# Shared experts computed in the route stage, router weights and input loaded in the first stage

### Which function is being tuned?

```python
def _L1_ffn_ref(x, w_router, corr_bias, gate_w, up_w, down_w, sh_gate_w, sh_up_w, sh_down_w):
    H, M, E, TOPK, G, TOPK_G, SH = 256, 176, 32, 6, 8, 4, 2
    ...
    logits = xf @ w_router
    scores = jax.nn.sigmoid(logits)
    sfc = scores + corr_bias
    # best 4 of 8 groups by the sum of their two best, then the best 6 of those experts
    ...
    topk_w = jnp.take_along_axis(scores, topk_idx, axis=1)
    combine = jnp.zeros((T, E), dtype=x.dtype).at[jnp.arange(T)[:, None], topk_idx].add(topk_w)
    ...
    routed = jnp.einsum('te,eth->th', combine, eo)
    shared = jax.nn.silu(xf @ sh_gate_w) * (xf @ sh_up_w) @ sh_down_w
    return (routed + shared).reshape(b, s, h)

x = x + 0.5 * _L0_ffn_ref(_layernorm(x), ...)     # weights held as 4-bit codes with scales
x = x + _L0_attn_ref(_layernorm(x), ...)
x = x + 0.5 * _L0_ffn_ref(_layernorm(x), ...)
x = x + 0.5 * _L1_ffn_ref(_layernorm(x), ...)
x = x + _L1_attn_ref(_layernorm(x), ...)
x = x + 0.5 * _L1_ffn_ref(_layernorm(x), ...)
```

### What was edited?

The eight turns of the shared experts (two for each chunk) leave the plan and the experts stage, and run in the route stage, in between the steps of choosing. Their operations are those of the experts stage (gate_up, down_head, down_tail, gates, h_high_part, product, h_low_part; bodies left out below), but they use buffers, semaphores and banks of their own, are not weighted by GpSimd, and are added to x in route. The logits are transposed ahead of the first shared product. The weights are turned back after the fourth shared turn, through two banks. The router's weights are loaded and split once, in the first stage; x is loaded there in four chunks from ScalarE's queue, ahead of its other work.

```diff
@@ -100,7 +100,7 @@
-        stored, x_in, values_done = k.sems("dq_stored"), k.sem("x_in_dq"), k.sem("values_done_dq")
+        stored, x_in, values_done = k.sems("dq_stored"), k.sems("x_in_dq", NCH), k.sem("values_done_dq")
...
@@ -139,13 +141,11 @@
-                    if u == 0:
-                        sp.dma_start(k.x[:], x_t).then_inc(x_in, 16)
-                        sp.dma_start(k.ident[:], ident).then_inc(x_in, 16)
             @block.tensor
             def _(pe):
                 def sum_mean(c):
+                    pe.wait_ge(x_in[c], 16)
...
-                pe.wait_ge(x_in, 32)
...
             @block.scalar
             def _(act):
+                for c in range(NCH):
+                    act.dma_start(k.x[:, :, chunk(c)], x_t[:, :, chunk(c)]).then_inc(x_in[c], 16)
+                act.dma_start(k.ident[:], ident).then_inc(ident_in, 16)
+                act.dma_start(router_raw[:], router).then_inc(router_in, 16)
                 nc.scalar.preload_act_table(ACT.Sqrt)
...
                 def make_diag(c):
+                    if c == 0:
+                        dve.wait_ge(ident_in, 16)
...
                 take_bits(0)
+                take_bits(1)
                 centre(0)
-                take_bits(1)
                 take_values(0)
...
+                dve.wait_ge(router_in, 16)
+                nc.vector.tensor_copy(k.router_high[:], router_raw[:]).then_inc(router_split, 1)
+                dve.wait_ge(router_split, 1)
+                nc.vector.tensor_tensor(k.router_low[:], router_raw[:], k.router_high[:].bitcast(F32), ALU.subtract
+                                        ).then_inc(router_split, 1)
...
+        return eng.value_load(k.plan[0:1, c + PAIRS_AT:c + PAIRS_AT + 1], min_val=TOPK, max_val=NE)
...
@@ -897,7 +908,7 @@
-def route(nc, k, tag, w_router, bias, plan_consts, w_rows):
+def route_and_shared(nc, k, tag, bias, plan_consts, w_rows, w_split):
...
@@ -911,17 +922,20 @@
-        shared_rows = sb("shared_rows", [EX - NE, NCH * CH])
+        gu = [sb(f"gu_sh{j}", [P, 2, KT, P], F32R) for j in range(3)]
+        dn = [sb(f"dn_sh{i}", [P, 2, HID], F32R) for i in range(2)]
+        acted, prod = [sb(f"acted_sh{i}", [P, CH]) for i in range(2)], [sb(f"prod_sh{i}", [P, CH]) for i in range(2)]
+        h_high, h_low, h_tail = sb("h_high_sh", [P, CH], F32R), sb("h_low_sh", [P, CH], F32R), sb("h_tail_sh", [P, CH], F32R)
...
+        SHARED_TURNS = NCH * (EX - NE)
+        y, gate, up, tails = [k.bank[0], k.bank[1]], k.bank[5], k.bank[6], k.bank[7]
+        GT, UT = slice(0, TAIL), slice(HALF, HALF + TAIL)
+        back_bank = [k.bank[2], k.bank[3]]
...
         with block:
             @block.sync
             def _(sp):
-                sp.dma_start(w_raw[:], w_router).then_inc(w_in, 16)
                 sp.dma_start(bias_row[:], bias.to_broadcast([P, NE])).then_inc(bias_in, 16)
                 sp.dma_start(consts[:], plan_consts).then_inc(bias_in, 16)
-                sp.wait_ge(ones_done, R + 1)
+
+                def gate_up_piece(j, i):
+                    wait_after(sp, gu_done[j], i)
+                    sp.dma_start(gu[j][:].rearrange("p i k z -> p i (k z)").bitcast(F32), w_split[NE + i % 2, j]
+                                 ).then_inc(gu_in[j], 16)
+
+                def down_piece(part, i):
+                    wait_after(sp, down_done[part], i)
+                    sp.dma_start(dn[part][:].bitcast(F32), w_split[NE + i % 2, 3 + part]).then_inc(dn_in[part], 16)
+
+                for j in range(3):
+                    gate_up_piece(j, 0)
+                for i in range(SHARED_TURNS):
+                    more = i + 1 < SHARED_TURNS
+                    if more:
+                        gate_up_piece(0, i + 1)
+                        gate_up_piece(1, i + 1)
+                    down_piece(0, i)
+                    if more:
+                        gate_up_piece(2, i + 1)
+                    down_piece(1, i)
                 sp.wait_ge(rows_out, NCH * R + NCH)
-                sp.dma_start(w_rows[0:NE], row_out[:]).then_inc(rows_stored, 16)
-                sp.wait_ge(rows_stored, 32 * R + 32)
+                sp.dma_start(w_rows, row_out[:]).then_inc(rows_stored, 16)
+                sp.wait_ge(rows_stored, 16 * R + 16)
 
             @block.tensor
             def _(pe):
-                pe.wait_ge(w_ready, 2 * R + 2)
...
@@ -967,37 +1012,121 @@
+                def gate_up(i, tiles=(0, 1, 2)):
+                    cols = chunk(i // 2)
+                    for j, out, freed in ((0, gate, acted_done[0]), (1, up, prod_done[0]), (2, tails, prod_done[1])):
+                        if j not in tiles:
+                            continue
+                        m = P if j < 2 else HALF + TAIL
+                        pe.wait_ge(gu_in[j], 16 * nth(i + 1))
+                        wait_after(pe, freed, i)
...
+                        last.then_inc(gu_done[j], 1)
+
+                def down_head(i):
+                    pe.wait_ge(dn_in[0], 16 * nth(i + 1))
+                    pe.wait_ge(h_split[0], nth(i + 1))
+                    if i % 2 == 0 and i:
+                        pe.wait_ge(y_added, NCH * R + i // 2)
...
+                    last.then_inc(down_done[0], 1)
+
+                def down_tail(i):
+                    pe.wait_ge(dn_in[1], 16 * nth(i + 1))
+                    pe.wait_ge(h_split[1], nth(i + 1))
...
+                    last.then_inc(down_done[1], 1)
+
+                def shared_turn(i):
+                    more = i + 1 < SHARED_TURNS
+                    if more:
+                        gate_up(i + 1, (0, 1))
+                    down_head(i)
+                    if more:
+                        gate_up(i + 1, (2,))
+                    down_tail(i)
+
                 for c in range(NCH):
                     pe.wait_ge(tanh_done, NCH * R + c + 1)
                     for t in range(4 * c, 4 * c + 4):
                         last = nc.tensor.transpose(turn_bank[:, t * NE:(t + 1) * NE], half_tanh[:, t * P:(t + 1) * P],
                                                    k.ident[0:NE, 0:NE])
                 last.then_inc(turned, 1)
+                gate_up(0)
+                for i in range(4):
+                    shared_turn(i)
                 pe.wait_ge(weight_done, R + 1)
                 for c in range(NCH):
+                    if c >= 2:
+                        pe.wait_ge(rows_out, NCH * R + c - 1)
                     for t in range(4 * c, 4 * c + 4):
-                        last = nc.tensor.transpose(logit_bank[c][0:NE, t % 4 * P:t % 4 * P + P], weight[:, t, 0:NE], k.ident[:])
+                        last = nc.tensor.transpose(back_bank[c % 2][0:NE, t % 4 * P:t % 4 * P + P], weight[:, t, 0:NE], k.ident[:])
                     last.then_inc(back, 1)
-
-
+                shared_turn(4)
+                shared_turn(5)
                 pe.wait_ge(placed, R + 1)
                 nc.tensor.matmul(turn_bank[0:EX, 0:NCH], before, active[:], start=True, stop=True)
                 nc.tensor.matmul(turn_bank[0:EX, NCH:2 * NCH], ones, active[:], start=True, stop=True
                                  ).then_inc(listed, 1)
+                shared_turn(6)
                 pe.wait_ge(one_hot, R + 1)
                 nc.tensor.matmul(turn_bank[0:1, 0:NCH * EX], number, at_place[:].rearrange("e c j -> e (c j)"),
                                  start=True, stop=True).then_inc(listed, 1)
+                shared_turn(7)
 
             @block.scalar
             def _(act):
-                nc.scalar.preload_act_table(ACT.Tanh)
+                nc.scalar.preload_act_table(ACT.Silu)
+
...
+                def shared_turn(i):
+                    gates(i, 0)
+                    if i:
+                        h_high_part(i - 1, 1)
+                    h_high_part(i, 0)
+                    gates(i, 1)
+
                 for c in range(NCH):
                     act.wait_ge(logits_done, NCH * R + c + 1)
                     nc.scalar.activation(half_tanh[:, chunk(c)], logit_bank[c][0:NE, :], ACT.Tanh, scale=0.5
                                          ).then_inc(tanh_done, 1)
+                act.wait_ge(cleared, R + 1)
+                for i in range(5):
+                    shared_turn(i)
                 for c in range(NCH):
                     act.wait_ge(back, NCH * R + c + 1)
-                    nc.scalar.activation(row_out[:, c], logit_bank[c][0:NE, :], ACT.Copy).then_inc(rows_out, 1)
+                    nc.scalar.activation(row_out[:, c], back_bank[c % 2][0:NE, :], ACT.Copy).then_inc(rows_out, 1)
+                shared_turn(5)
+                shared_turn(6)
+                shared_turn(7)
+                h_high_part(SHARED_TURNS - 1, 1)
 
             @block.vector
             def _(dve):
...
@@ -1011,37 +1140,75 @@
...
+                def add_chunk(c):
+                    dve.wait_ge(down_done[1], nth(2 * c + 2))
+                    for kt in range(KT):
+                        x = k.x[:, kt, chunk(c)]
```

(141 more changed lines are left out.)

27 lines of the change are left out of this document (11 added, 16 removed).

### What does the profiler show before the change?

How to read it: one execution, slowest core, us unless ns; L and a number is a source line. 1 busy time by engine, 2 the same in 40 slices (tenths; PEclk the granted TensorE clock), 3 DMA queues, 4 the chain that set the end, 5 groups by cost and what they waited for, 6 DMA issues and landing times. The chain is left out here.

```text
span 3078.3 us, 48334 instructions
## 1 busy us (share of the span) xinstructions
PE 2733.8 (89%) x13056; PEld 2185.4 (71%) x13056; DVE 1788.3 (58%) x2671; ACT 1507.8 (49%) x3107; POOL 778.5 (25%) x639
## 2 busy tenths in 40 slices
PE   3799978989897999589999889989899897699998
PEld 2588757778775888367787568768677685478776
DVE  6345557778684455545555447657476575555554
ACT  2444357667674444233333266666656664233333
POOL 3500023222224200033433231211312211243333
PEclk7899989999998999699999889999999998799999
DMA  4345411101011355067777411111211110477777
GB/s 161 120 156 189 140 44 34 32 27 36 27 37 53 126 192 192 13 215 240 241 241 243 126 58 33 50 41 31 58 34 41 48 34 5 144 242 244 238 244 228
DMA packets 208260, 358.56 MB, mean 116 GB/s; under 512 B 23436, under 2 KB 52620, under 8 KB 207756
## 3 DMA queue, kind: packets, MB, share of 16 engines
q1 hardware_dynamic: 206032, 351.63, 36.3%
q10 hardware_dynamic: 2176, 6.29, 0.5%
HBM read 298.56 MB, written 59.28 MB: 116 GB/s over the span
## 5 line engine op out<-in xcount | busy, mean ns | idle before, releaser
L754 POOL TENSOR_TENSOR acted_f<-acted_f,w_all_f 128x512 f32<-128x512 f32 x254 | 329.0, 1295 | 600.4 <-ACT acted_f L831 586.7
L1534 ACT ACTIVATE probs_a<-probs_a,minus_peak_a 128x256 f32<-128x256 f32 (+1 forms) x512 | 239.2, 470 | 31.9 <-DVE minus_peak_a L1682 31.9
L1262 POOL TENSOR_TENSOR wi_low_a<-w_in_a,wi_high_a 128x256 fp32r<-128x256 f32 (+1 forms) x98 | 98.7, 1008 | 531.2 <-ACT wi_high_a L1503 531.2
L625 DVE TENSOR_TENSOR prod_f<-acted_f,banks 128x512 f32<-128x512 f32 x128 | 87.9, 687 | 236.0 <-ACT acted_f L592 236.0
L870 DVE TENSOR_TENSOR h_tail_f<-prod_f,h_tail_f 48x512 fp32r<-48x512 f32 x127 | 167.2, 1317 | 98.6 <-ACT h_tail_f L839 98.6
L837 ACT ACTIVATE h_high_f<-prod_f 128x512 fp32r<-128x512 f32 x127 | 80.3, 632 | 274.7 <-DVE prod_f L860 267.1
L1262 POOL TENSOR_TENSOR wo_low_a<-w_out_a,wo_high_a 128x256 fp32r<-128x256 f32 x128 | 120.8, 944 | 351.4 <-ACT wo_high_a L1508 351.4
L775 PE MATMUL banks<-xn_low_f,gu_f 128*128 128x512 f32 x508 | 199.5, 393 | 0.0
L774 PE MATMUL banks<-xn_high_f,gu_f 128*128 128x512 f32 x508 | 199.3, 392 | 0.1
L776 PE MATMUL banks<-xn_high_f,gu_f 128*128 128x512 f32 x508 | 197.9, 390 | 0.0
L862 DVE TENSOR_TENSOR prod_f<-acted_f,banks 48x512 f32<-48x512 f32 x127 | 87.8, 692 | 181.3 <-POOL acted_f L754 181.1
(11 more groups left out here) (300 smaller groups left out, 7914.7 us busy)
## 6 DMA issues: line engine op xcount, KB each, us to landing
gu_f<-expert_split SPq DMA_DIRECT2D x381, 256.0 KB, 3.1
dn_f<-expert_split SPq DMA_DIRECT2D x254, 256.0 KB, 3.6
expert_split<-ex_split_f SPq DMA_DIRECT2D x96, 512.0 KB, 3.0
w_all_f<-combine_rows SPq DMA_DIRECT2D x127, 256.0 KB, 3.8
ex_raw_f<-in_ffn_raw SPq DMA_DIRECT2D x96, 256.0 KB, 3.4
w_out_a<-in_attn_o SPq DMA_DIRECT2D x128, 128.0 KB, 2.1
w_qk_a<-in_attn_qk SPq DMA_DIRECT2D x64, 256.0 KB, 2.6
w_in_a<-in_attn_q SPq DMA_DIRECT2D x66, 128.0 KB, 2.0
```

Of the source, the lines that this page charges most:

```text
L754: nc.gpsimd.tensor_tensor(acted[i][z].unsqueeze(1), acted[i][z].unsqueeze(1), w_all[z, bass.ds(n & 1, 1)], ALU.mult).then_inc(weighted[i], 1)
L1262: nc.gpsimd.tensor_tensor(low, raw, high.bitcast(F32), ALU.subtract).then_inc(done, 1)
L1534: last = nc.scalar.activation(row, row, ACT.Exp, bias=minus_peak[b][:, i, s:s + 1], accum_out=total[b][:, i, s:s + 1])
```

### What were the times without the change?

| what | us |
|---|---|
| median of 3 executions | 3080.9 (3075.16 to 3085.66) |
| the profiled execution | 3080.06, its span 3078.3 |
| TensorE busy, of the span | 2733.8 |
| VectorE busy, of the span | 1788.3 |
| second route stage, start of its first load to the cast of the plan | 2600.14 to 2642.5 |
| first expert matmul after it | 2647.88 |
| 2617 to 2640 (route): TensorE / VectorE busy, granted clock | 3.99 / 19.23, 0.50 |
| 2660 to 3070 (experts): TensorE / VectorE busy, granted clock | 404.58 / 216.97, 1.00 |
| 0 to 14.2 (first stage): VectorE busy, GB/s moved | 2.14, 259 |
| 22 to 40 and 40 to 60 (first stage): VectorE busy | 14.13 of 18, 17.64 of 20 |
| expert turns in both passes (down tails recorded) | 127, of which 16 shared |

### Did it help?

The edit saved 1.3% of the run time.

The changed kernel takes 3043.4 us (median of 4, 3036.0 to 3050.7) beside 3083.3 us for the kernel before (3075.2 to 3086.9): a ratio of 0.9874, interval 0.9842 to 0.9906. The profiled execution after is the fastest of its four, 3036.03 us with a span of 3034.2.

What follows compares the result with a forecast made beforehand. TensorE was taken to bound the expert loop and VectorE the route stage. Saving 51 and adding 34 nets 17 a pass, 34 for two; with 6 from the first stage, 3080.9 becomes 3041, forecast as 3045 us, range 3032 to 3062.

Steps and rivals of the forecast that it cites:

- allowance of 4 for missed stalls: Whole kernel: the sum of 3041 us was raised to 3045, as missed stalls were held likelier than gains.
- Removed from the loop: Expert loop, bound by TensorE: 8 shared turns fewer per pass at 6.40 us each, 51.2 us saved.
- The route stage: Route, whose end VectorE sets: 43 - 4 + 27 + 5 + 6 = 77 us, 34 more a pass.
- VectorE's own time: Route: three operations of 0.69 and a tail low part of 1.36, 3.4 us a turn, 27 for eight.
- The waits: Route: some 6 us for reloaded weights, chunk sums, and the weights' return behind the tail of turn 3.
- The head: Start of route: without the router's load and split, logit matmuls begin some 3.5 us sooner, giving back about 4.
- The first stage: Kernel start: x chunks asked for first and second bits moved into VectorE's 11.56 us gap take back 6 us.
- The strongest way to slower: Route: short waits keep TensorE at half clock, turns 12.8 us, stage about 120, end near 3127; chance of slower 0.03.

### Why was the prediction right?

The forecast was 3045 us (3032 to 3062) with 0.93 on faster; 3043.4 us was measured, against 3083.3 before. The saving of 39.8 us is that of the forecast's sum, 40, before its allowance of 4 for missed stalls. The mechanism was in the main as forecast; that the sum fits so closely is in part luck, as two of its terms were off by 4 to 5 us a pass in opposite directions.

**The main cause** is that 16 shared expert turns (8 a pass) left a loop in which TensorE is full and went under a chain of VectorE operations in the route stage, during which TensorE had been busy 13 of 48 us. With the same turns in the same stage but behind the plan, so that nothing overlaps, the kernel took 3081.6 us (0.9985 of before); with them under choosing, 3043.4. The stage took 100.0 us up to the first expert matmul in the one and 80.8 in the other, with equal busy time on TensorE and VectorE. Without the move, with the earlier loads alone, the kernel took 3070.6 us, so the overlapped turns gave 27 of the 40 us; put behind the plan they cost 11.

**Removed from the loop: 8 x 6.40 = 51.2 us a pass.** The loops shortened by 51.0 and 51.8 us. TensorE sets the loop and its turns are equal, so this term could be read from the distance between two turns.

**The route stage, 43 us forecast to become 77.** It was 42.4 us up to the plan, and in the second pass it became 75.6 up to the last addition to x (2574.8 to 2650.4), 74.0 in the first; up to the first expert matmul it grew by 31.9 and 33.0, forecast 34. Two terms within it were mis-sized, in opposite directions.

- *VectorE's own time, 3.4 us a turn, was too high.* The tail's low part (the tail is the last 48 of an expert's 176 channels) was priced at 1.36 us from the expert loop and took 0.69 in route, so a turn costs 2.75 us there, 22 for eight and not 27. In the loop it runs while GpSimd weights the next activations (the operation from 2685.63, GpSimd from 2685.15 to 2686.45); in route GpSimd is silent. With GpSimd given needless multiplications during the first two thirds of route, the same operation took 1.72, 1.63 and 0.69 us beside them and 0.69 behind them, and the kernel took 3090.7 in the one execution of it. The Trainium skill, page "SBUF — State Buffer", section "Who interferes with whom", says that a VectorE instruction with two SBUF inputs contends with a GpSimd instruction that reads SBUF, and one with at most one such input outside the two-port modes does not; the trace agrees in the main: 0.69 us became 1.4 to 1.8 for most operations with two SBUF inputs, 0.7 to 1.1 for four that ran beside GpSimd too, and the products that read PSUM stayed at 0.69.
- *The waits, put at some 6 us, were too low.* VectorE idled 13.3 us between its first choosing step and the stage's end, the longest of them 3.79 us after the weights, and 1.5 to 2.0 before each of the four additions to x. About 3.5 us of waits in the old chain disappeared (the reductions over the weight rows and two steps of the plan no longer wait), which leaves some 10 us more than before. The forecast named the return behind the tail of turn 3, and missed what the clock adds: TensorE had idled 4.97 us before that tail and the granted clock fell to half, so its matmuls started 0.43 us apart and not 0.23 until about 2625. With that tail's low part moved ahead of the weights, the return followed them 2.65 us sooner, but then waited 0.71 us for a copy on ScalarE and met half clock for 10.3 us, and the kernel took 3044.3 us, the same within noise. How the 10 us divide among the order, the clock and ScalarE is not shown.

**The head, about 4 us back a pass.** The first logit matmul starts 0.04 us after the stage's first load and not 4.5; VectorE's first choosing step comes 9.7 us in and not 13.1, so 3.4. The rest went to the clock: of the 24 logit matmuls 14 run at half of it after the change, and 9 before.

**The first stage, 6 us.** It gave 4.8 (93.84 against 98.62 for the first feed-forward matmul). VectorE's idle time before its first step on x fell from 11.56 us to 1.70 and 1.59 around the second bits, but the scales, loaded at the same time as x, came later, and VectorE waits 4.20 us for GpSimd's first product. With the loads, the second bits and the router's weights alone changed, the kernel took 3070.6 us, ratio 0.9963, about 11 us less: 4 for the first stage and 3.4 a pass for the head.

**The strongest way to slower, TensorE at half clock throughout route,** did not come: the mean granted clock of the stage is 0.90. TensorE was busy 68 of 81 us. Half clock was granted for the first 14 logit matmuls, behind a pause of 3.93 us, and behind the pause of 4.97 us; TensorE's other waits within the stage's work were 0.7 us or less, and the clock stayed full through them. The Trainium skill, page "TensorE: Matmul & The Clock Gate", section "Why this matters for your kernels", advises against long idle gaps between bursts of matmuls; the trace agrees, with half clock behind the 3.93 and the 4.97 us. A shorter pause was no safeguard: in the run with the tail's low part moved, the clock fell at about 2624.2, behind a pause of 2.06 us and while the four matmuls after it ran, ahead of a further pause of 1.52 us, and it stayed at half longer (0.51 over 10.3 us). The price put on this way was also too high: by the distance between starts, 0.43 us against 0.23, the 28 matmuls of a turn take 12.0 us at half clock and not 12.8, and how eight such turns, 102 us, would lengthen the stage by 77 is not worked out.

### What carries over to other kernels?

Look for a stage in which the engine that bounds the rest of the kernel waits on a chain of another engine, and move into it work that depends on nothing in that chain. In this kernel such work was worth its full time in the stage it left, and cost in the stage it entered only what it added to the engine of the chain, plus the waits that the common order made; TensorE's share fitted into its idle time there. Price that addition with the neighbours it will have there: the same VectorE operation cost 0.69 or 1.36 us by whether GpSimd was running. And when moving a load to the front, ask what it pushes back.

### What did the runs show of the hardware?

- While GpSimd ran multiplications back to back (1.43 us each), VectorE's operations on 512 float32 elements a partition with both inputs in SBUF, 0.69 us each by themselves, took mostly 1.4 to 1.8 us, three took 0.9 to 1.1 and one stayed at 0.69; MAX8, a sum reduction and operations with an input in PSUM did not change. A tensor_scalar of 128x128, which has one tensor input, went from 0.23 to 1.17 us.
- A shorter wait did not bring a faster TensorE. Behind a pause of 4.97 us its work ran at half clock for 5 to 6 us. Where the pause was 2.06 us, followed by four down matmuls and then pauses of 1.52 and 0.71 us around transposes, the clock was at half for about 10 us; it fell as the four matmuls ended, ahead of the 1.52 us. What decides it these runs do not show.
